# A causal attention whose query and key weights are multiplied out on the chip, in a fused two-layer kernel

**Trace summary.** One profiled execution on the slowest core, in us unless ns is written; L12 is line 12 of the kernel. 1 busy time (PEld: TensorE's weight loads), 2 busy tenths in 40 slices (PEclk: granted clock), 3 DMA queues, 4 the chain that ended last, 5 costly groups with the idle time before them and its releaser, 6 DMA issues.

```text
span 722.4 us, 13085 instructions
## 1 busy us (share of the span) xinstructions
PE 659.3 (91%) x3654; PEld 508.6 (70%) x3654; DVE 587.1 (81%) x1873; ACT 486.4 (67%) x978; POOL 309.0 (43%) x793
## 2 busy tenths in 40 slices
PE   3466679999999999999999999999999999999994
PEld 2354557787878777777878787777868787767652
DVE  1566778989898898889898898889897998877672
ACT  2243548587786878686877877686877868676623
POOL 1234443445453535536454535436454535340311
PEclk9787979999999999999999999999999999999997
DMA  6000000000000010101000000101000000000001
GB/s 226 12 4 15 1 16 0 16 1 16 15 15 15 1 30 2 31 0 29 0 15 16 5 25 0 30 0 29 0 21 9 15 0 0 15 1 15 16 0 30
DMA packets 18678, 12.51 MB, mean 17 GB/s; under 512 B 704, under 2 KB 18240, under 8 KB 18368
## 3 DMA queue, kind: packets, MB, share of 16 engines
q1 hardware_dynamic: 18624, 11.95, 5.5%
HBM read 7.75 MB, written 4.19 MB: 17 GB/s over the span
## 4 chain that ended last, share of the span: by engine, by line
PE 68%; DVE 14%; ACT 7%; issue 6%; POOL 3%; DMA 1%; DVEq 0%; ACTq 0%; SPq 0%; POOLq 0%
PE bank L556 13%; PE bank L351 8%; PE bank L353 8%; PE bank L352 8%; PE bank L360 8%; PE bank L439 2%; PE bank L466 2%; PE bank L411 2%; PE bank L454 2%; DVE conv L954 2%; DVE gu L1067 1%; PE bank L477 1%; PE bank L510 1%; PE bank L478 1%; PE bank L523 1%
## 5 line engine op out<-in xcount | busy, mean ns | idle before, releaser
L556 PE MATMUL bank<-hid,whole 128*128 128x512 f32 x288 | 147.2, 593 | 0.8 <-DVE hid L1070 0.8
L351 PE MATMUL bank<-x3T_hi,w_hi 128*128 128x512 f32 x288 | 138.2, 480 | 1.8 <-DVE gu L1067 1.4
L738 ACT ACTIVATE silu<-bank 128x512 f32<-128x512 f32 x144 | 86.4, 600 | 65.0 <-PE bank L353 61.9
L1067 DVE TENSOR_TENSOR gu<-silu,bank 128x512 f32<-128x512 f32 x128 | 86.7, 677 | 41.1 <-ACT silu L738 18.5
L353 PE MATMUL bank<-x3T_hi,w_lo 128*128 128x512 f32 x288 | 113.5, 394 | 0.0
L352 PE MATMUL bank<-x3T_lo,w_hi 128*128 128x512 f32 x288 | 112.7, 391 | 0.0
L1171 POOL TENSOR_TENSOR moment<-stats 128x4 f32<-128x4 f32 x192 | 44.8, 266 | 150.1 <-DVE stats L881 134.3
L1077 DVE TENSOR_TENSOR hid<-gu,bank 128x512 f32<-128x512 f32 x128 | 87.2, 681 | 1.8 <-PE bank L556 0.8
L351 PEld LDWEIGHTS bank<-x3T_hi,w_hi 128*128 128x128 f32 x288 | 54.2, 188 | 31.0 <-ACT silu L738 9.9
L1157 POOL TENSOR_TENSOR qk<-rope_c,rope_s 128x512 f32<-128x512 f32 x32 | 40.6, 1280 | 82.6 <-DVE rope_s L843 82.6
L1171 POOL TENSOR_TENSOR rstd<-moment,whole 128x4 f32<-128x4 f32 x64 | 64.7, 1011 | 5.0
(11 more groups left out here) (196 smaller groups left out, 1635.7 us busy)
## 6 DMA issues: line engine op xcount, KB each, us to landing
x_in<-x SPq DMA_DIRECT2D x16, 256.0 KB, 2.9
out<-x SPq DMA_DIRECT2D x16, 256.0 KB, 2.3
whole<-w_whole SPq DMA_DIRECT2D x1, 1198.5 KB, 5.7
w_raw<-w SPq DMA_DIRECT2D x1, 1152.0 KB
w_raw<-w SPq DMA_DIRECT2D x1, 546.0 KB, 7.0
whole<-w_whole SPq DMA_DIRECT2D x16, 32.0 KB
whole<-w_whole SPq DMA_DIRECT2D x1, 64.0 KB
```

Source lines behind the costliest of these rows:

```text
L351: mm(out, wh, mh, start=True, stop=False)
L556: mm(YB[:], whole[:, a:a + P], hid[:, c % 2], start=c == 0, stop=c == CHUNKS).then_inc(p_w2.sem, 1)
L738: fn(silu[:, c % 2], GB[:], ACT.Silu).then_inc(a_silu.sem, 1)
L1067: tt(gu[:, c % 2], silu[:, c % 2], UB[:], ALU.mult).then_inc(v_gu.sem, 1)
```

**Timings so far.**

- median of 3 runs: 725.48 us (723.78 to 726.61)
- profiled execution, span: 722.4 us
- PE busy (matmuls): 659.3 us, 91%
- DVE busy: 587.1 us, 81%
- ACT busy: 486.4 us, 67%
- POOL busy: 309.0 us, 43%
- chain that ended last: PE 68%, DVE 14%, ACT 7%, issue 6%, POOL 3%

**Computes.**

```python
def _layernorm(x, axis=-1, eps=1e-05):
    m = jnp.mean(x, axis=axis, keepdims=True)
    v = jnp.var(x, axis=axis, keepdims=True)
    return (x - m) / jnp.sqrt(v + eps)
...
    def _L1_attn_ref(x, W, b):
        DK = 128
        qkv = jnp.einsum('btc,cd->btd', x, W) + b
        q, k, v = jnp.split(qkv, 3, axis=-1)
        scale = 1.0 / math.sqrt(DK)
        weights = jnp.einsum('btc,bTc->btT', q, k) * scale
        T = weights.shape[-1]
        mask = jnp.tril(jnp.ones((T, T), dtype=jnp.float32))
        logits = jnp.where(mask == 0, jnp.float32(-9000000000000000.0), weights)
        attention = jax.nn.softmax(logits, axis=-1)
        values = jnp.einsum('btT,bTc->btc', attention, v)
        return values
...
    x = _layernorm(x + _L0_attn_ref(...))
    x = _layernorm(x + _L0_ffn_ref(...))
    x = _layernorm(x + _L1_attn_ref(x, L1_attn_W, L1_attn_b), axis=-1)
    x = _layernorm(x + _L1_ffn_ref(...))
```

**Patch.** With the score weights M = Wq Wk^T (scaled), q·k is x M x^T plus terms of the biases. M is made once, in turn 0: PE transposes Wq and Wk, multiplies them, and DVE adds a correction per row so that x2T plus one can stand as keys; the correction, the biases and the column sums of Wv are put into w_score, b_score and b_value. Per block, c_project has one matmul with w_score where it had two, it writes B0 instead of B1, c_value no longer waits for ACT's copy of q, ACT writes one projection instead of two, and x2T takes the place of ckT in the scores. ACT adds the one in its copy to x2T. The new buffers and semaphores are left out of the diff here.

```diff
@@
             pe.wait_ge(setup_a.sem, 4)
+            def fold_transpose():
+                pe.wait_ge(w_in.sem, 16)
+                nc.tensor.transpose(GB[:, 0:P], raw("cq"), ident)
+                nc.tensor.transpose(YB[:, 0:P], raw("ck"), ident).then_inc(p_fold.sem, 1)
+            def fold_product():
+                pe.wait_ge(a_fold.sem, 1)
+                pe.wait_ge(v_fold.sem, 5)
+                mm(UB[:, 0:P + 1], wq_t[:], wk_t[:], start=True, stop=True)
+                mm(UB[:, 2 * P:2 * P + 1], wk_t[:, 0:P], bcq_s[:], start=True, stop=True)
+                mm(UB[:, 3 * P:4 * P], const("ones"), raw("cv"), start=True, stop=True).then_inc(p_fold.sem, 1)
+            def fold_bias():
+                pe.wait_ge(v_fold.sem, 11)
+                mm(GB[:, 0:1], centre[:], b_plain[:], start=True, stop=False)
+                mm(GB[:, 0:1], bk_rows[:], bcq_s[:], start=False, stop=False)
+                mm(GB[:, 0:1], w_score[:], minus_one[:], start=False, stop=True).then_inc(p_fold.sem, 1)
             def a_xT_(n, half, load):
                 pe.wait_ge(x_ld[half].sem, x_ld[half].at(load))
                 if started(n):
@@
                 transpose_tiles(B0, lambda t: x2[:, t], ident).then_inc(p_xT[2].sem, 1)
             def c_project(n):
+                if not started(n):
+                    pe.wait_ge(v_fold.sem, 12)
                 pe.wait_ge(a_xT[2].sem, a_xT[2].at(n))
-                mm(B1[:], raw("cq"), xT[2][:], start=True, stop=True).then_inc(p_cq.sem, 1)
-                mm(B0[:], raw("ck"), xT[2][:], start=True, stop=True).then_inc(p_ck.sem, 1)
+                mm(B0[:], w_score[:], xT[2][:], start=True, stop=True).then_inc(p_cq.sem, 1)
             def c_value(n):
-                pe.wait_ge(a_cq.sem, a_cq.at(n))
                 for t in range(TILES):
                     last = mm(tile(B1, t), tile(xT[2], t), raw("cv"), start=True, stop=True)
                 last.then_inc(p_cv.sem, 1)
             def c_scores(n):
-                pe.wait_ge(a_ck.sem, a_ck.at(n))
+                pe.wait_ge(a_cq.sem, a_cq.at(n))
                 for s, b in ((0, B0), (1, B1)):
                     if s == 1:
                         pe.wait_ge(v_cv.sem, v_cv.at(n))
                     q0, q1 = tile(cqT, 2 * s), tile(cqT, 2 * s + 1)
-                    k0, k1 = tile(ckT, 2 * s), tile(ckT, 2 * s + 1)
+                    k0, k1 = tile(xT[2], 2 * s), tile(xT[2], 2 * s + 1)
                     mm(b[:, 0:P], ident_b[:], causal_b[:], start=True, stop=False)
                     mm(b[:, 0:P], q0, k0, start=False, stop=True)
@@
             def turn(i, odd, load=None):
                 a, b, c, d, e = live(i), live(i - 1), live(i - 2), live(i - 3), live(i - 4)
                 if a: a_xT_(i, odd, load)
+                if not started(i): fold_transpose()
                 if d: d_hidden(i - 3, 1 - odd, 0)
                 if d: d_cT(i - 3)
                 if c: c_scores(i - 2)
@@
                 if d: d_down(i - 3, 0)
                 if b: b_small(i - 1)
                 if a: a_v_(i)
+                if not started(i): fold_product()
                 if d: d_hidden(i - 3, 1 - odd, 2)
                 if a: a_kv(i)
                 if a: a_qT_(i)
@@
                 if b: b_up(i - 1)
                 if d: d_hidden(i - 3, 1 - odd, 6)
                 if d: d_down(i - 3, 5)
+                if not started(i): fold_bias()
                 if a: a_aT(i)
                 if d: d_hidden(i - 3, 1 - odd, 7)
                 if d: d_down(i - 3, 6)
@@
                     fn(routed(hi(name)), by_unit(name), ACT.Copy).then_inc(setup_a.sem, 1)
                     fn(hi(name, CHUNKS * P), shared(name), ACT.Copy).then_inc(setup_a.sem, 1)
+            def fold_query():
+                act.wait_ge(p_fold.sem, 1)
+                fn(wq_t[:], GB[:, 0:P], ACT.Copy, scale=C_SCALE).then_inc(a_fold.sem, 1)
+            def c_xT(n):
+                act.wait_ge(p_xT[2].sem, p_xT[2].at(n))
+                if started(n):
+                    act.wait_ge(p_s.sem, p_s.at(n - 1))
+                fn(xT[2][:], B0[:], ACT.Identity, bias=const("ones")[:, 0:1]).then_inc(a_xT[2].sem, 1)
             def copy_xT(n, k, b):
                 act.wait_ge(p_xT[k].sem, p_xT[k].at(n))
                 fn(xT[k][:], b[:], ACT.Copy).then_inc(a_xT[k].sem, 1)
@@
                 act.wait_ge(p_dnT.sem, p_dnT.at(n))
                 fn(downT[:], B0[0:3 * SUB, :], ACT.Copy).then_inc(a_dnT.sem, 1)
-            def c_qkv(n):
+            def c_query(n):
                 act.wait_ge(p_cq.sem, p_cq.at(n))
-                fn(cqT[:], B1[:], ACT.Identity, scale=C_SCALE, bias=bcq_s[:]).then_inc(a_cq.sem, 1)
-                act.wait_ge(p_ck.sem, p_ck.at(n))
-                fn(ckT[:], B0[:], ACT.Identity, bias=const("bck")).then_inc(a_ck.sem, 1)
+                if not started(n):
+                    act.wait_ge(v_fold.sem, 12)
+                fn(cqT[:], B0[:], ACT.Identity, bias=b_score[:]).then_inc(a_cq.sem, 1)
             def c_exp(n):
                 for s, b in ((0, B0), (1, B1)):
@@
                 a, b, c, d, e = live(i), live(i - 1), live(i - 2), live(i - 3), live(i - 4)
                 if d: d_silu(i - 3, 0)
                 if a: x0_hi(i)
+                if not started(i): fold_query()
                 if second(i): split_late()
                 if c: c_exp(i - 2)
                 if a: a_vT_(i)
@@
                 if d: d_silu(i - 3, 7)
                 if b: b_layer_norm(i - 1)
                 if d: d_silu(i - 3, 8)
-                if b: copy_xT(i - 1, 2, B0)
-                if b: c_qkv(i - 1)
+                if b: c_xT(i - 1)
+                if b: c_query(i - 1)
                 if d: d_y(i - 3)
             for i in range(LEAD):
@@
                 for name in ("w1", "w3"):
                     tt(routed(lo(name)), by_unit(name), routed(hi(name).bitcast(F32)), ALU.subtract).then_inc(setup_v.sem, 1)
                     tt(lo(name, CHUNKS * P), shared(name), hi(name, CHUNKS * P).bitcast(F32), ALU.subtract).then_inc(setup_v.sem, 1)
+            def fold_ready():
+                nc.vector.tensor_copy(wk_t[:, P:P + 1], const("bck")).then_inc(v_fold.sem, 1)
+                ts(centre[:], ident, -1.0 / P, None, ALU.add).then_inc(v_fold.sem, 1)
+                ts(bk_rows[:], const("ones"), const("bck"), 1.0 / P, ALU.mult, ALU.mult).then_inc(v_fold.sem, 1)
+                nc.vector.memset(minus_one[:], -1.0).then_inc(v_fold.sem, 1)
+                dve.wait_ge(p_fold.sem, 1)
+                nc.vector.tensor_copy(wk_t[:, 0:P], YB[:, 0:P]).then_inc(v_fold.sem, 1)
+            def fold_weights():
+                dve.wait_ge(p_fold.sem, 2)
+                red(qk_sum[:], UB[:, 0:P], AX.X, ALU.add).then_inc(v_fold.sem, 1)
+                nc.vector.tensor_copy(b_plain[:], UB[:, 2 * P:2 * P + 1]).then_inc(v_fold.sem, 1)
+                tt(b_value[:], const("bcv"), UB[:, 3 * P:4 * P], ALU.subtract).then_inc(v_fold.sem, 1)
+                dve.wait_ge(v_fold.sem, 6)
+                tt(qk_gap[:], UB[:, P:P + 1], qk_sum[:], ALU.subtract).then_inc(v_fold.sem, 1)
+                dve.wait_ge(v_fold.sem, 9)
+                ts(qk_lift[:], qk_gap[:], 1.0 / P, None, ALU.mult).then_inc(v_fold.sem, 1)
+                dve.wait_ge(v_fold.sem, 10)
+                ts(w_score[:], UB[:, 0:P], qk_lift[:], None, ALU.add).then_inc(v_fold.sem, 1)
+            def fold_done():
+                dve.wait_ge(p_fold.sem, 3)
+                nc.vector.tensor_copy(b_score[:], GB[:, 0:1]).then_inc(v_fold.sem, 1)
+                dve.wait_ge(v_fold.sem, 12)
             def heads(ap):
                 return ap.rearrange("p (h d) -> p h d", d=HD)
@@
             def c_value(n):
                 dve.wait_ge(p_cv.sem, p_cv.at(n))
-                tt(cv[:], tiles(B1[:]), const("bcv").unsqueeze(1).broadcast_to([P, TILES, P]), ALU.add).then_inc(v_cv.sem, 1)
+                tt(cv[:], tiles(B1[:]), b_value[:].unsqueeze(1).broadcast_to([P, TILES, P]), ALU.add).then_inc(v_cv.sem, 1)
             def c_res(n):
                 dve.wait_ge(a_exp.sem, a_exp.at(n))
@@
             def turn(i, odd):
                 a, b, c, d, e = live(i), live(i - 1), live(i - 2), live(i - 3), live(i - 4)
+                if not started(i): fold_ready()
                 if d: d_gu(i - 3, 0)
                 if c: c_max(i - 2)
                 if d: d_hid(i - 3, 0)
@@
                 if d: d_gu(i - 3, 3)
                 if b: b_logits(i - 1)
                 if a: a_kv(i)
+                if not started(i): fold_weights()
                 if d: d_hid(i - 3, 3)
                 if b: b_first(i - 1)
                 if b: b_weigh(i - 1)
@@
                 if d: d_hid(i - 3, 5)
                 if b: b_res(i - 1)
                 if a: a_att(i)
+                if not started(i): fold_done()
                 if c: r_groups(i - 2, 1)
                 if d: d_gu(i - 3, 6)
                 if c: r_groups(i - 2, 2)
```

(18 more changed lines are left out.)

**Estimate beforehand.** PE was taken to bound the full turns, with DVE's chain to comb limiting the gain: 725.5 - 3.5 (full turns) - 3.3 (turns 1, 2, 16) + 2.5 (folding) = 721.2 us; predicted 721, 8 in 10 between 713 and 726.5.

**After the run.** Change in run time: -0.27%.

The changed kernel takes 723.76 us (median of 12 runs, 721.31 to 724.22) where the kernel before takes 725.07 us (12 runs, 723.78 to 726.61): a ratio of 0.9973, 95% interval 0.9965 to 0.9982. That is 1.3 us less, clear of the noise and under a third of the 4.3 us that were forecast. The two profiled executions span 722.4 and 720.1 us.

What follows compares the result with a forecast made beforehand.

Steps and rivals of the forecast that it cites:

- 4.3 us that were forecast: Whole kernel: 725.5 us less 3.5 in full turns, less 3.3 in turns 1, 2 and 16, plus 2.5 folding, giving 721.2 us.
- The wait for comb: 13 full turns: PE comes 0.86 us earlier, gains 0.27 us each, 3.5 us in all, then waits about 0.6 us.
- The slack: Full turns: 0.32 us from comb's end to PE's load of it, some 0.27 us after a hand-over.
- The first and last turns: Turns 1, 2 and 16: whole matmul counts, about 1.6 us in turn 1, 0.86 us in each other, 3.3 us.
- The folding, put at 2.5 us: Turn 0: transposes fall into a wait; products take about 1 us, partly hidden; DVE's six steps delay taps and att.
- the work per block: Dropped product with Wk: forecast gain of 3.5 us in the 13 full turns and 3.3 us in turns 1, 2 and 16.

**Why the prediction was wrong.**

**What decided the outcome.** Of the 13.8 us that the 16 products with Wk take of PE, 1.3 us arrived. The main cause is that PE soon meets DVE's chain of small steps to comb (the router's weights, spread out, which PE must have before it goes on with the next turn), and that DVE meets stops at its loop which the kernel before partly hides. Three pairs of kernels show the parts. With six of DVE's steps ahead of comb left out and no stop at the loop branch in either kernel, the change was worth 12.7 us (722.35 against 709.68 us). With the steps kept and 14 turns written out, so that the loop hardly counts, it was worth 6.9 us (721.88 against 714.98 us). With the loop as it stands it was worth 1.3 us. Taken in this order, DVE's chain takes 5.8 us and the loop 5.6 us.

**The wait for comb: right in kind, wrong in size, and near in the sum by luck.** The forecast said that PE would come 0.86 us earlier, gain 0.27 us in each of 13 full turns, 3.5 us, and wait the rest, about 0.6 us, for comb. PE does wait for comb, and from the comb of turn 2 to that of turn 15 the profiled kernels differ by 2.6 us. But no turn gained 0.27 us: turn 3 gained nothing, turns 4 and 5 gained 0.6 us each, a turn inside the loop body 0.17 us, and one across the branch nothing. The slack was read too small. It was taken up to PE's weight load for comb, 0.32 us behind comb's end, where the first matmul starts 0.55 us behind it (0.61 us with the turns written out) and can start 0.05 us behind it. And the forecast left out DVE's stop at the loop branch, 7.5 us in four times in the kernel before. There a turn across the branch takes 40.5 us against 39.8 us, so the stop costs 0.7 us; in the changed kernel 40.5 us against 39.2 us, so it costs 1.3 us. With 14 turns written out the kernel before gained 3.2 us and the changed one 8.8 us. The two errors, a slack too small and a stop left out, have opposite signs. The wait of 0.62 us in the changed kernel's loop stands in a turn that gained only 0.17 us, so that its size doesn't bear the forecast out.

**The first and last turns, put at 3.3 us: a step that failed.** The forecast took the whole product as gained in turns 1, 2 and 16. The product of turn 16 gave 0.7 us. In the fill, the changed kernel without the folding reached the first comb at 103.5 us against 104.0 us before, with 34.1 us at the low clock in both, so turns 1 and 2 gave 0.5 us, and the three 1.2 us. That PE waits there for others, so that its own time counts little, was not tested.

**The folding, put at 2.5 us: the other step that failed.** Making the product of the weights in turn 0 costs 4.8 us (718.95 us with it left out against 723.76 us). Three parts can be told apart. Its own work, DVE's steps ahead of att (the output of the first attention), was counted with room to spare: the out-projection of turn 0 starts 1.4 us later, and the first comb 1.5 us later than with the folding left out. The second part was missing: 13 more instructions on DVE move its loop in the instruction stream. With 13 idle memsets in place of the folding the kernel took 721.50 us instead of 718.95 us, and five new stops of 0.3 us stood in the loop, as in the changed kernel, whose full turns take 1.5 us more than without the folding. With 14 turns written out these take 509.5 us with the folding and 509.7 us without it. The third part, 1.8 us, is the difference between medians (4.8 us) and traces (3.0 us), and lies in the clock, as said below.

**What the stop at the branch is.** The Trainium skill, "Runtime: NRT & Kernel Launch", section "Instruction fetch mechanics", tells of waits at taken branches for instructions to be fetched. The traces agree: one packet of the instruction queue starts behind each of the four branches where the stop is 1.8 us, two where it is 4.5 us, and none stands in the loop where there is no stop. The 0.3 us inside the body is no branch, and its cause stays open.

**What stays open.** Of the changed kernel's twelve timed executions those with a mean granted clock of 0.963 to 0.968 took 723.2 to 724.2 us and those at 0.969 to 0.975 took 721.3 to 722.0 us, while the kernel without the folding stayed at 0.969 to 0.970. The profiled execution, at 0.970, is of the quicker sort; the two traces differ by 2.3 us and the medians by 1.3 us. Whether the folding itself brings the slower sort isn't shown: the kernel with the 13 memsets and no folding had one such execution in four (0.965, 723.36 us). Nor was the place of the loops of the other engines tested, which the folding moves as well (PE's by 17 instructions).

By the parts: the work per block was forecast at 6.8 us (3.5 and 3.3) and measured at 6.2 us by the medians, 5.3 us by the traces (4.1 in the full turns and 1.2 in the others); the folding was forecast at 2.5 us and measured at 4.8 us by the medians, 3.0 us by the traces. That the work per block came so near is luck: its two terms missed in opposite directions.

**What to carry to other kernels.**

Time taken from the busiest engine is worth only as much as the next engine's chain leaves: find the first thing behind the cut that the engine takes from another, and read how long it lies ready, up to the first matmul that uses it and not up to its weight load (0.6 us here, and 0.3 us by the load, against a cut of 0.86 us). Then look at the other engine's waits for "issue": stops of 1.8 us that cost 0.7 us each while partly hidden cost 1.3 us once that engine's chain set the pace. And where a hardware loop is long, try the same kernel with a few idle instructions ahead of it, or with the loop written out, before judging an edit of some microseconds; here 13 idle instructions were worth 9 us in one kernel and cost 2.6 us in another. The row of instruction packets on the page tells whether a loop fetches its instructions again (38 against 18 packets here).

**What the runs showed of the hardware.**

DVE's stop at the back edge of its loop was 1.8 to 2.0 us in the kernel before, up to 4.5 us with a body six steps shorter per turn, and absent with that same shorter body 13 instructions later. Leaving out work thus made a kernel 0.8% slower. With the stop the loop held 20 packets of the instruction queue between DVE's first and last branch, without it none. A store by DVE that PE waited for was used 0.05 to 0.15 us after its end.
